# Attention over PSUM alone: masks and VectorE's leaky sums out, logits as TensorE columns, x + bias/2 on GpSimd

## The diff under test

In `update_nodes` the attention vectors are multiplied into the weight once, which gives four more columns of `W3`; TensorE then makes the logits with a second, four-column matmul for each block and half. A bound on the size of the logits, from the norm of these columns, scales each source logit to a `level` between 0.5 and 15.5, and the running maximum is taken directly over the fp8 counts with `min(count, level)`. The maximum of the first group is taken in `update_nodes`. GpSimd forms x + c2/2 and VectorE doubles it and adds the product in one pass. In `attention` the masks and VectorE's leaky sums go, and every unit has its leaky sum in PSUM (two buffers, as before).

```diff
+REACH, MID = C1 / 2 - 0.5, C1 / 2
+SLACK = 2e-6
...
+                p.wait_ge(halved, 1)
+                for g, (s0, k) in enumerate(GROUPS):
+                    need(p, taken, g - 1)
+                    p.tensor_tensor(shifted[:, g % 2, 0:k, :], X[:, s0:s0 + k, :], half_c2[:].broadcast_to((P, k, D)),
+                                    ALU.add).then_inc(shiftd, 1)
...
-                            m = nc.tensor.matmul(pt[0:P, 2, j * 128:(j + 1) * 128], xt[:, i, j * P:(j + 1) * P], W3[:, i, :],
-                                                 start=i == 0, stop=i == 1)
+                            nc.tensor.matmul(pt[0:P, 2, j * 128:(j + 1) * 128], xt[:, i, j * P:(j + 1) * P],
+                                             W3[:, i, 0:128], start=i == 0, stop=i == 1)
+                        for i in range(2):
+                            m = nc.tensor.matmul(pt[0:P, 3, j * 4:(j + 1) * 4], xt[:, i, j * P:(j + 1) * P],
+                                                 W3[:, i, 128:132], start=i == 0, stop=i == 1)
...
+                    if s == 0:
+                        pe.wait_ge(squared, 1)
+                        for i in range(2):
+                            m = nc.tensor.matmul(po[:, 0, 0:2], ones[:], wa_dot[:, i, :], start=i == 0, stop=i == 1)
+                        m.then_inc(summed_w, 1)
...
+                        a.wait_ge(summed_w, 1)
+                        a.activation(bound[:, 0, :], po[:, 0, 0:2], ACT.Sqrt, bias=tiny[:], scale=D * 1.01).then_inc(bounded, 1)
...
+                def take_best(i):
+
+                    k = GROUPS[0][1]
+                    for h in range(2):
+                        b = best[:, h, 0:k * P]
+                        t = C[:, i, 0:k * P]
+                        if i == 0:
+                            ins = v.tensor_scalar(b, t, level[:, i, h:h + 1], None, ALU.min)
+                        else:
+                            v.wait_ge(bestd, 2 * (i - 1) + h + 1)
+                            ins = v.scalar_tensor_tensor(b, t, level[:, i, h:h + 1], b, ALU.min, ALU.max)
+                        ins.then_inc(bestd, 1)
...
-                    v.tensor_tensor(z[:, 0:k, :], po[:, 0:k, :],
-                                    c2[:].rearrange("p (a f) -> p a f", a=1).broadcast_to((P, k, D)), ALU.add).then_inc(taken, 1)
+                    v.wait_ge(shiftd, g + 1)
+                    v.scalar_tensor_tensor(z[:, 0:k, :], shifted[:, g % 2, 0:k, :], 2.0, po[:, 0:k, :], ALU.mult,
+                                           ALU.add).then_inc(taken, 1)
                     v.wait_ge(taken, g + 1)
-                    link(v.scalar_tensor_tensor(z[:, 0:k, :], X[:, s0:s0 + k, :], 2.0, z[:, 0:k, :], ALU.mult, ALU.add))
...
-                    for i in range(2):
-                        m = v.tensor_tensor(prod[:, i, 0:k, :], pt[0:P, 2, 0:k * 128].rearrange("p (k d) -> p k d", d=128),
-                                            al[:, i:i + 1, :].broadcast_to((P, k, 128)), ALU.mult)
-                    m.then_inc(heads_out, 1)
+                    v.tensor_copy(logit[:, :, s0:s0 + k, :].rearrange("p i k h -> p k i h"),
+                                  pt[0:P, 3, 0:k * 4].rearrange("p (k i h) -> p k i h", i=2, h=2)).then_inc(heads_out, 1)
                     v.wait_ge(heads_out, g + 1)
-                    for i in range(2):
-                        link(v.tensor_reduce(tab["logit"][:, i, s0:s0 + k, :],
-                                             prod[:, i, 0:k, :].rearrange("p k (h d) -> p k h d", h=2),
-                                             op=ALU.add, axis=AX.X))
+                    for h in range(2):
+                        m = v.tensor_scalar(level[:, s0:s0 + k, h], logit[:, 0, s0:s0 + k, h], per[:, h:h + 1], MID,
+                                            ALU.mult, ALU.add)
+                    m.then_inc(leveled, 1)
+
+                v.tensor_scalar(half_c2[:, 0, :], c2[:], 0.5, None, ALU.mult).then_inc(halved, 1)
+                for i in range(2):
+                    link(v.tensor_tensor(wa[:, i], W3[:, :, 0:128], al[:, i:i + 1, :].broadcast_to((128, 2, 128)), ALU.mult))
+                for i in range(2):
+                    link(v.tensor_reduce(W3[:, :, 128 + 2 * i:130 + 2 * i], wa[:, i].rearrange("p i (h d) -> p i h d", h=2),
+                                         op=ALU.add, axis=AX.X))
+                v.tensor_tensor(wa_dot[:], W3[:, :, 128:130], W3[:, :, 128:130], ALU.mult).then_inc(squared, 1)
                 for s in range(NG + 2):
                     if s < NG:
                         hidden(s)
+                    if s == 0:
+                        v.wait_ge(bounded, 1)
+                        link(v.reciprocal(per[:], bound[:, 0, :]))
+                        link(v.tensor_scalar(per[:], per[:], REACH, None, ALU.mult))
+                    for i in blocks_at(s - 1):
+                        v.wait_ge(leveled, s - 2)
+                        take_best(i)
                     if 0 <= s - 1 < NG:
                         normalize(s - 1)
                     if s >= 2:
                         logits_of(s - 2)
-
-
-BIG = 1e30
+                for i in blocks_at(NG + 1):
+                    v.wait_ge(leveled, NG)
+                    take_best(i)
...
-                    nc.tensor.matmul(pz[:, u // 2 % 2, 0:k * P], ones3[:], low_row[:, n % 2, 0:k * P], start=False, stop=False,
+                    pe.wait_ge(high_done, u + 1)
+                    nc.tensor.matmul(pz[:, u % 2, 0:k * P], ones3[:], low_row[:, n % 2, 0:k * P], start=False, stop=False,
                                      skip_group_check=True).then_inc(added, 1)
...
-                        if NB * n + i + 2 < UNITS and in_psum(NB * n + i + 2):
+                        if NB * n + i + 2 < UNITS:
                             add_low(NB * n + i + 2)
...
-                def mask(g, i):
-
-                    s0, k = GROUPS[g]
-                    u = NB * g + i
-                    need(a, bestd, 2 * (u - EB + 1))
-                    a.activation(masks[:, u % EB, 0:k * P], C[:, i, s0 * P:(s0 + k) * P], ACT.Identity, bias=minus_half[:], scale=BIG).then_inc(masked, 1)
...
-                    a.activation(pz[:, u // 2 % 2, 0:k * P], apart[:, n % 2, 0:k * P], ACT.Relu,
+                        a.wait_ge(exps, u - 1)
+                    a.activation(pz[:, u % 2, 0:k * P], apart[:, n % 2, 0:k * P], ACT.Relu,
                                  bias=el_rest[:, i, h:h + 1]).then_inc(high_done, 1)
...
-                    if in_psum(u):
-                        a.wait_ge(added, u // 2 + 1)
-                        ins = a.activation(e[:, q, 0:k * P], pz[:, u // 2 % 2, 0:k * P], ACT.Exp, bias=el_low[:, i, h:h + 1])
-                    else:
-                        a.wait_ge(leaked, u // 2 + 1)
-                        ins = a.activation(e[:, q, 0:k * P], leaky[:, u // 2 % LB, 0:k * P], ACT.Exp, bias=el_low[:, i, h:h + 1])
-                    ins.then_inc(exps, 1)
+                    a.wait_ge(added, u + 1)
+                    a.activation(e[:, q, 0:k * P], pz[:, u % 2, 0:k * P], ACT.Exp, bias=el_low[:, i, h:h + 1]).then_inc(exps, 1)
...
-                for i in range(NB):
-                    mask(0, i)
                 row(0)
                 a.wait_ge(chain, 2)
+                high(0)
...
-                        if u + 3 < UNITS and in_psum(u + 3):
-                            high(u + 3)
+                        if u + 2 < UNITS:
+                            high(u + 2)
...
+                link(v.scalar_tensor_tensor(er_off[:], bound[:, 0:1, :].broadcast_to((P, NB, 2)), SLACK - MID / REACH,
+                                            logit[:, 1, :, :], ALU.mult, ALU.add))
...
-                    u = NB * g + i
-                    v.wait_ge(masked, u + 1)
+                    s0, k = GROUPS[g]
+                    u = NB * (g - 1) + i
                     if i == 0:
                         need(v, best_turned, g)
                     for h in range(2):
                         b = best[:, h, 0:k * P]
-                        t = masks[:, u % EB, 0:k * P]
+                        t = C[:, i, s0 * P:(s0 + k) * P]
                         if i == 0:
-                            ins = v.tensor_scalar(b, t, logit[:, 0, i, h:h + 1], None, ALU.min)
+                            ins = v.tensor_scalar(b, t, level[:, i, h:h + 1], None, ALU.min)
                         else:
                             v.wait_ge(bestd, 2 * (u - 1) + h + 1)
-                            ins = v.scalar_tensor_tensor(b, t, logit[:, 0, i, h:h + 1], b, ALU.min, ALU.max)
+                            ins = v.scalar_tensor_tensor(b, t, level[:, i, h:h + 1], b, ALU.min, ALU.max)
                         ins.then_inc(bestd, 1)
 
...
-                    link(v.tensor_tensor(m, top[:, 0:k, :], er, ALU.add))
+                    link(v.scalar_tensor_tensor(m, top[:, 0:k, :], 1 / REACH, bound[:, 0:1, :].broadcast_to((P, k, 2)),
+                                                ALU.mult, ALU.mult))
```

(92 more changed lines are left out.)

11 lines of the change are left out of this document (2 added, 9 removed).

## The computation

```python
# layer 3, update (aggr: the sum of gated messages per node)
upd = silu(concatenate([h, aggr], -1) @ U1 + c1) @ U2 + c2
return h + upd                       # then x = layernorm(x + that)
# layer 4, attention of 2 heads of 64
h = (feat @ W).reshape(N, H, D)
el = sum(h * attn_l, -1); er = sum(h * attn_r, -1)
e = leaky_relu(el[src] + er[dst], 0.2)
m = segment_max(e, dst); ee = exp(e - m[dst])
alpha = ee / segment_sum(ee, dst)[dst]
out = relu(segment_sum(alpha * h[src], dst) + gat_bias)
return relu(out @ lin_W + lin_b)     # then x = layernorm(x + that)
```

## Baseline

| | us |
|---|---|
| time, median of 3 runs | 2420.61 (2420.12 to 2431.34) |
| the profiled execution, its own time | 2424.47 |
| its span | 2422.7 |
| update, then attention (attention's first instruction at 1799.66) | about 1700 to 2423 |
| busy in 1700 to 1750: PE, DVE, ACT, POOL | 47.84, 24.21, 26.80, 0.00 of 50 |
| busy in 2000 to 2200: PE, DVE, ACT, POOL | 158.91, 197.03, 157.80, 10.32 of 200 |
| granted clock of TensorE in 1700 to 1750, in 2000 to 2200 | 1.00, 0.90 |

### Profiler output for the unedited kernel

One profiled execution on the slowest core, in us unless ns is written; L12 is line 12 of the kernel. 1 busy time (PEld: TensorE's weight loads), 2 busy tenths in 40 slices (PEclk: granted clock), 3 DMA queues, 4 the chain that ended last, 5 costly groups with the idle time before them and its releaser, 6 DMA issues. The chain is left out here.

```text
span 2422.7 us, 36760 instructions
## 1 busy us (share of the span) xinstructions
PE 2037.5 (84%) x9303; PEld 1140.0 (47%) x9304; DVE 1567.1 (65%) x3808; ACT 1211.0 (50%) x1924; POOL 843.8 (35%) x901
## 2 busy tenths in 40 slices
PE   4777779999999997599999999996954767877797
PEld 2333435555555454477777777774641222222224
DVE  6999832311121233477777777774478999999996
ACT  2489812322222222355555454552545778778786
POOL 3677800011121223577777777773000000000000
PEclk8999789999999999799999999998976999899997
DMA  5300010010000010233333333333000000000000
GB/s 179 110 1 1 1 28 2 5 3 1 6 2 1 6 27 21 76 106 103 102 106 103 101 102 103 99 103 58 1 6 1 1 1 9 9 1 9 9 1 21
DMA packets 130493, 98.42 MB, mean 41 GB/s; under 512 B 77115, under 2 KB 115598, under 8 KB 130098
## 3 DMA queue, kind: packets, MB, share of 16 engines
q0 software_dynamic: 22848, 70.61, 10.4%
q1 hardware_dynamic: 103942, 22.74, 5.1%
q10 hardware_dynamic: 3564, 3.40, 0.4%
HBM read 89.41 MB, written 20.03 MB: 45 GB/s over the span
## 5 line engine op out<-in xcount | busy, mean ns | idle before, releaser
L1005 PE MATMUL cv_py<-counts,part 125*128 125x500 fp8e4 (+1 forms) x2800 | 536.4, 353 | 0.7 <-ACT cv_W L1119 0.7
L1355 POOL DMA_INDIRECT gm_hs<-table,gm_slot x416 | 450.0, 1082 | 182.7 <-issue 100.8
L1900 PE MATMUL at_pn<-at_w,heads 125*65 125x500 f32 (+1 forms) x700 | 349.2, 609 | 105.4 <-DVE at_w L2141 104.9
L1387 PE MATMUL gm_pg<-gm_W,gm_hid 128*128 128x256 f32 x1664 | 388.5, 387 | 0.0
L1005 PEld LDWEIGHTS cv_py<-counts,part 125*128 125x128 f16 x2800 | 257.8, 98 | 274.0 <-issue 5.2
L1387 PEld LDWEIGHTS gm_pg<-gm_W,gm_hid 128*128 128x128 f32 x1664 | 308.7, 190 | 82.6 <-issue 44.6
L1420 ACT ACTIVATE gm_high<-gm_gate 128x1024 f16<-128x1024 f32 x104 | 109.9, 1057 | 261.4 <-DVE gm_gate L1455 261.4
L779 PE MATMUL cs_acc<-cs_oh_k,cs_oh_s 128*125 128x500 bf16 x547 | 172.2, 436 | 70.9 <-DVE cs_oh_k L732 39.6
L2141 DVE SCALAR_TENSOR_TENSOR at_w<-at_e,counts 125x500 f32<-125x500 f32 (+1 forms) x350 | 212.4, 624 | 13.6 <-ACT at_e L2006 11.6
L2097 DVE SCALAR_TENSOR_TENSOR at_best<-at_masks,logit,at_best 125x500 f32<-125x500 f32 (+1 forms) x336 | 212.1, 676 | 0.8 <-ACT at_masks L1976 0.8
L1461 DVE SCALAR_TENSOR_TENSOR gm_low<-gm_gate,gm_high 128x1024 f16<-128x1024 f32 x104 | 127.5, 1226 | 125.2 <-ACT gm_high L1420 116.7
(11 more groups left out here) (315 smaller groups left out, 3085.5 us busy)
## 6 DMA issues: line engine op xcount, KB each, us to landing
gm_attr_t<-attr_t SPq DMA_DIRECT2D x416, 32.0 KB
attr_t<-in_edge_attr_t POOLq DMA_DIRECT2D x1, 12500.0 KB, 43.5
edge_all<-pairs SPq DMA_DIRECT2D x416, 1.0 KB, 1.6
gm_hs<-table,gm_slot POOLq DMA_INDIRECT x416
X<-in_x ACTq DMA_DIRECT2D x5, 625.0 KB
table<-X SPq DMA_DIRECT2D x6, 500.0 KB
out<-at_y POOLq DMA_DIRECT2D x6, 500.0 KB, 8.2
pairs<-nat SPq DMA_DIRECT2D x1, 768.0 KB
```

The costliest lines, as they stand in the source:

```text
L1005: m = nc.tensor.matmul(py[:, (L * NG + g) % 2, h, 0:k * P], part[:, i, h * 128:(h + 1) * 128], C[:, i, s0 * P:(s0 + k) * P], start=first a ...
L1355: p.indirect_dma_start(out=hs[:, q, j, :], out_offset=None, in_=dram["table"], in_offset=bass.IndirectOffsetOnAxis(ap=slot[:, q, j:j + 1], ...
L1387: m = nc.tensor.matmul(pg[:, j, :], hid[:, q, j % 2, i, j // 2 * ET:(j // 2 + 1) * ET], W2[:, i, :], start=False, stop=False, skip_group_c ...
L1900: nc.tensor.matmul(pn[:, n % 2, 0:k * P], H[:, i, n % 2, :], w[:, u % WB, 0:k * P], start=first, stop=last).then_inc(used, 1)
```

## Timing with the edit

Change in run time: -0.74%.

| | before | after |
|---|---|---|
| time, median of 7 runs each | 2423.99 us (2420.12 to 2431.34) | 2407.84 us (2397.84 to 2413.05) |
| ratio, 95% interval | | 0.9926 (0.9901 to 0.9951) |
| span of the profiled execution | 2422.7 us | 2396.1 us |

The kernel became 0.7% faster, where 4% was forecast: 2408 us against 2327.

The account below looks back on a forecast made before the run. The prediction took VectorE to bound attention and TensorE the update. Its terms summed as 2421 - 70 - 2 - 31 + 11 = 2329 us; it predicted 2327 us, range 2302 to 2356.

Parts of the forecast that it names:

- the forecast of 75: Attention: without leaky sums VectorE needs 1.82 - 0.33 = 1.49 us a unit, 75 us for a group of 50 units.
- a time 2 us lower still: Whole kernel: the terms sum to 2329 us, while the time predicted is 2327 us.
- VectorE bounds attention, 1.61 us of 1.82 a unit: Attention before: weigh 0.63 us, maximum step 0.65 and half a leaky sum make 1.61; the other 0.21 is small work.
- the change leaves it 1.49: Attention: taking the leaky sums off VectorE cuts its unit from 1.82 us by 0.33 to 1.49.
- only some waits will show: 77 us a wide group, 14 us gained, 70 us in all: Attention: three engines near 1.4 us a unit, some waits; 77 us, saving 14 for each of five wide-maximum groups, 70 us.
- 0.94 us of product and at most 0.42 of added row: Attention, TensorE's unit at full clock: 1.89 / 2 = 0.94 us of product, one whole added row at most 0.42, plus transposes.
- 2 x 0.67 = 1.34: Attention, ScalarE's unit: exp and high part take at most 1.34 us, plus copies and tables.
- The sixth group gains 2 us: Attention's sixth wide group has a narrow maximum; TensorE and ScalarE hold it, so it gains say 2 us.
- 31 us of the first maximum leave attention: The first group's maximum, alone ahead of attention for 31.28 us, moves into the update: 31 us saved.
- the update grows by 11: Update: 100 more loads of 125-column weights at up to 0.21 us, partly hidden, with the maximum's tail some 11 us more.
- VectorE is half idle there: Update: VectorE is idle about half the time and loses further work, TensorE bounds the stage; the moved maximum goes there.
- The rival, TensorE at 1.2 GHz through attention, near 2540 us: Attention: at 1.2 GHz product and added row take about 2.3 us, 0.5 over 1.82 for 300 units; slower, chance 0.03.

## Review

### Why the prediction missed

**The main cause.** Taking the leaky sums off VectorE did free it: it falls to 73.4 us of work for 50 wide units, as the forecast of 75 had it. But TensorE and ScalarE were within a few us of that and became the limit. TensorE's unit (one source block, one head) is 1.34 us at full clock (0.99 of product, 0.35 of added row), which with transposes is 75 to 78 us busy in an interval of 83.0 for 50 units; ScalarE's unit is 1.37 us. With the added row left out the kernel took 2367.7 us, with ScalarE's high part on a quarter of the columns 2382.7, with both 2332.7, against 2407.8; only with both did 50 wide units fall to 75.1 us, close to VectorE's 73. With VectorE's leaky sums put back the kernel took 2404.9 us, no difference from the change. What is left of the gain is the maximum's move: with the first maximum put back in front of attention the kernel took 2424.5 us, the time of before (ratio 0.9991, 0.9969 to 1.0013).

Point by point, where the forecast's terms add up to 92 us (it then named a time 2 us lower still), against 26.6 us in the spans:

- *VectorE bounds attention, 1.61 us of 1.82 a unit, and the change leaves it 1.49.* Right: VectorE was busy 98% of a wide interval, and 50 units at 1.49 us are 75 us, against 73.4 busy after.
- *The other two engines come close but only some waits will show: 77 us a wide group, 14 us gained, 70 us in all.* This step failed. The terms were there: 0.94 us of product and at most 0.42 of added row are up to 1.36 us for TensorE, and transposes came on top. They were set beside VectorE's 1.49, which includes its group work, instead of being carried to a sum of their own. That sum is 1.34 x 50 = 67 us and some 8 us for the rest at full clock (75.1 us busy in the interval whose clock was 0.98). ScalarE's 2 x 0.67 = 1.34 measured 1.37, and with some 10 us of copies and table loads it needs an estimated 78.5 us. The two wait for each other by turns, and the interval came out at 83.0: in one of 82.4 us TensorE was busy 75.1, waited 5.1 for ScalarE's high parts and 2.2 for weighed units. How much of this the two PSUM buffers add is open, as no run had a third. From attention's start to the fourth layer-norm sum the gain, without the 31 us of the first maximum, was 43 us; for the 230 units up to there the forecast's 14 us a group of 50 come to 64.
- *The sixth group gains 2 us; the narrow one does not enter the sum.* Wrong, with a loss of 30.3 us over the last 120 units. Where the maximum turns narrow, VectorE had held 50 wide units at 76.5 us before (75.2 busy), less than the other two now need; in the 70 units behind them it was not the limit at all (54.6 busy of 74.8 us). The change adds a high part on ScalarE and a row on TensorE for every second unit. These 120 units took 151.3 us before, 181.6 after, 161.5 without the added row, 176.9 with ScalarE lightened and 144.5 with both: leaving out TensorE's row gives back 20 of the 30 us, lightening ScalarE alone 5. The granted clock was lower as well: in the stretch where wide units end and narrow ones begin it was 0.75 of 2.4 GHz on average against 0.83 before, and at 1.2 GHz a wide unit takes 2.46 us of TensorE. What the clock alone cost, no run separates. The page "TensorE: Matmul & The Clock Gate" of the Trainium skill, under "What's actually happening", has just these two levels, with the lower one after idleness. The trace agrees on the levels, and on the idleness only in part: at about 2306 us the clock fell to 0.50 right after TensorE had stood idle for 2.48 us, but at about 2214 us it fell to 0.50 when TensorE had been busy for 8.5 of the 10 us before. Both times it stayed there for 12 us or more in which TensorE was busy throughout.
- *31 us of the first maximum leave attention; the update grows by 11, most of it second weight loads, as VectorE is half idle there.* The 31 us are right (37.0 us of waiting became 5.7). The update grew by 19.6 us (125.8 to 145.4). With the logit columns in the same matmul the update was 136.1 us, so the second matmuls with their loads cost 9.3 us. With the maximum out of it, it was 130.7, so the maximum costs 14.7. The two make 24.0, more than the growth; that VectorE's saved passes give the difference back is likely and not shown. The forecast's reason why the maximum would hide, VectorE's idle half, held in the middle of the update, where a wide step takes 17.57 us with the maximum and without, and failed in the last steps: 12 of the 14.7 us are lost behind the fifth group's layer-norm sum (40.0 us against 27.8), where the maximum stands ahead of the next sums in VectorE's program order and TensorE's granted clock is 0.70 against 0.98. An average of idle time says nothing of where in program order the work is put.
- *The rival, TensorE at 1.2 GHz through attention, near 2540 us.* It did not come; the granted clock was 0.94 to 0.98 in the stretches of wide units with a wide maximum. That TensorE becomes the limit was in it, but only at half clock; it needed no slow clock to be so.

### What to carry to other kernels

When work is taken from the bounding engine and handed to two that come close, write one full sum for each engine per period, the group's small work included; the period is at least the largest, and here 83 us with two engines level, where lightening either one left it at 78 to 81. Do the same for the short groups at the end, where the engine relieved was little or not at all the limit and the added work counts in full. Work moved into an engine's idle time is free only if nothing critical stands behind it in that engine's program order.

### What the runs showed of the hardware

- A high part that overwrites the PSUM buffer just read by exp waits in the program for that exp, and started 0.75 us after exp's start, 0.09 after its end, while exp started 0.62 us after a high part. In the kernel before, where the high part went into a buffer read earlier, ScalarE's instructions of 500 columns started 0.60 us apart (2124.49, 2125.09, 2125.69). The page "ScalarE: Activation LUTs" of the Trainium skill, under "What ACT_TABLE_LOAD costs", says that back-to-back activations overlap by about 93 ns. The trace agrees for the independent ones (0.67 and 0.71 us long, 0.60 apart); the dependent one got no overlap. The 0.62 and the 0.75 us are ScalarE's unit of 1.37.
- Four more fp32 columns over the same 125-column weights cost 0.36 us where the 128 cost 0.52: one block with both took 0.88 us at full clock (1788.35 to 1789.23), and the second matmul started 0.52 us into it, which leaves it 0.36. Joined to the first, a step of four blocks was 1.70 us shorter, 0.43 a block. "TensorE: Matmul & The Clock Gate" in the Trainium skill, under "LDWEIGHTS (loading the stationary operand)", has a load's time go by the weights' columns; the trace agrees, with 0.51 or 0.52 us busy for the four loads beside either matmul.
- A fused minimum and maximum that reads the counts in fp8 starts every 0.66 us (5.28 us for eight), as it did from fp32 masks (0.65).
